# Routing spread over steps 10 to 21, scatters and gathers over consecutive steps, no weighting in step 54

**Profiler page.** The page is one execution under the profiler, slowest core; times in us unless marked ns, Lnnn a source line. Parts: engine busy times, 40 slices in busy tenths (PEclk is TensorE's granted clock), DMA queues, the critical chain, the costliest instruction groups (busy, mean ns, idle before and its releaser), DMA issues. The chain is left out here.

```text
span 2542.3 us, 41619 instructions
## 1 busy us (share of the span) xinstructions
PE 2121.4 (83%) x12906; PEld 1573.5 (62%) x12906; DVE 1882.2 (74%) x2557; ACT 1944.0 (76%) x3638; POOL 1971.4 (78%) x1394
## 2 busy tenths in 40 slices
PE   6787767988889888888888888888888898888994
PEld 3555545666666666666666566666666676667762
DVE  3999987887877787776877788777777778785211
ACT  6888866887887878888787978878788887776342
POOL 4999988777988779886889769887798878894312
PEclk8898788998999989998999989999899989999996
DMA  5444435665566656566566655665566666665762
GB/s 174 165 159 162 152 119 192 206 211 174 190 222 201 191 194 207 182 215 181 190 205 210 195 184 185 220 212 179 188 209 201 209 197 195 201 203 170 217 198 67
DMA packets 325644, 478.42 MB, mean 188 GB/s; under 512 B 32024, under 2 KB 207408, under 8 KB 325424
## 3 DMA queue, kind: packets, MB, share of 16 engines
q1 hardware_dynamic: 317232, 458.97, 56.7%
q0 software_dynamic: 8192, 16.79, 2.1%
HBM read 445.82 MB, written 29.83 MB: 187 GB/s over the span
## 5 line engine op out<-in xcount | busy, mean ns | idle before, releaser
L1102 POOL TENSOR_TENSOR state<-state,rows_bc 128x1024 f32<-128x1024 f32 x512 | 1204.5, 2360 | 122.0 <-DVE last L1291 107.2
L663 PE MATMUL y_acc<-ident,state 128*128 128x128 f32 x4096 | 572.2, 286 | 125.2 <-POOL state L1102 124.7
L663 PEld LDWEIGHTS y_acc<-ident,state 128*128 128x128 f32 x4096 | 489.9, 148 | 179.7 <-POOL state L1102 152.9
L1283 DVE TENSOR_TENSOR_SCAN state<-decay,last,drive 128x512 f32<-128x512 f32 x400 | 501.5, 1274 | 108.0 <-ACT decay L852 52.6
L1283 DVE TENSOR_TENSOR_SCAN state<-decay,drive 128x512 f32<-128x512 f32 x400 | 477.7, 1215 | 90.1 <-ACT decay L852 74.0
L1091 POOL TENSOR_TENSOR drive<-dtu,rows_bc 128x512 f32<-128x512 f32 x288 | 367.8, 1277 | 74.8 <-DMA rows_bc<-bc_rows 70.4
L805 PE MATMUL scratch<-xsT,w 128*128 128x128 f32 x2704 | 403.1, 293 | 0.0
L805 PEld LDWEIGHTS scratch<-xsT,w 128*128 128x128 f32 x2704 | 337.6, 196 | 88.5 <-issue 88.5
L840 ACT ACTIVATE decay<-dt,a_neg 128x512 f32<-128x512 f32 x512 | 361.4, 713 | 20.3 <-POOL dt L1109 19.2
L1260 DVE TENSOR_TENSOR drive<-dtu,rows_bc 128x512 f32<-128x512 f32 x512 | 348.9, 681 | 3.2 <-DMA rows_bc<-bc_rows 0.3
L696 PE MATMUL scratch<-xnT,in_u 128*128 128x512 f32 x512 | 270.4, 677 | 58.5 <-DVE place L1345 32.6
(11 more groups left out here) (153 smaller groups left out, 2981.8 us busy)
## 6 DMA issues: line engine op xcount, KB each, us to landing
rows_bc<-bc_rows SPq DMA_DIRECT2D x512, 512.0 KB, 4.4
w<-in_W SPq DMA_DIRECT2D x522, 256.0 KB
xs<-x_sorted SPq DMA_DIRECT2D x184, 64.0 KB, 3.9
y_sorted<-ys SPq DMA_DIRECT2D x88, 128.0 KB, 3.9
rows_bc<-in_W SPq DMA_DIRECT2D x30, 256.0 KB
xn<-in_x SPq DMA_DIRECT2D x8, 512.0 KB, 7.7
res<-in_x SPq DMA_DIRECT2D x8, 512.0 KB, 6.3
out<-x SPq DMA_DIRECT2D x8, 512.0 KB, 5.2
```

The costliest lines, as they stand in the source:

```text
L663: mm = pe.matmul(y_acc[:, i, h * P:(h + 1) * P], state[:, k % 4, h, i * P:(i + 1) * P], ident[:], start=False, stop=(n == N - 1), is_trans ...
L1102: pool.tensor_tensor(state[:, k % 4], state[:, k % 4], rows_bc[:, row(q, k), 1:2, :].to_broadcast([P, NH, CH]), ALU.mult).then_inc(product ...
L1283: dve.tensor_tensor_scan(state[:, k % 4, h, :], decay, drive, last[:, n, h:h + 1] if s % NC else 0.0, ALU.mult, ALU.add).then_inc(scan_rea ...
```

**Starting point.**

| | before |
|---|---|
| median of 3 runs | 2549.82 us (2549.61 to 2551.94) |
| profiled execution, its time / its span | 2544.19 us / 2542.3 us |
| TensorE busy | 2121.4 us, 83% |
| VectorE busy | 1882.2 us, 74% |
| ScalarE busy | 1944.0 us, 76% |
| GpSimd busy | 1971.4 us, 78% |
| granted TensorE clock, mean | 0.921 |

**Computes.**

```python
# x: (8, 1024, 128) float32; 8 batches, each handled as one unit of work
x = layernorm(x + (res + mamba(xn, f_...) + flip(mamba(flip(xn), b_...))))    # d_inner 256, 16 states, scan over 1024 steps
# mixture of experts: 8 experts, hidden size 512, the best 2 for each token
gate_logits = x @ Wg + bg
top_vals, top_idx = jax.lax.top_k(gate_logits, 2)
w = jax.nn.softmax(top_vals, axis=-1)
combine = jnp.sum(one_hot(top_idx, 8) * w[..., None], axis=-2)
h = einsum('td,edh->eth', xf, W0) + b0
g = silu(einsum('td,edh->eth', xf, W1) + b1)
y = einsum('eth,ehd->etd', h * g, W2) + b2
out = einsum('te,etd->td', combine, y)
x = layernorm(x + out)
```

**Patch.** The routing's parts move to later and separate steps. The transposes stay at step 10; the logits go from step 11 to 12; the choice of the best two, done in one piece after step 12, becomes a first best after step 14 and a second best after step 15; the rank matmul goes from step 13 to 17; the exponential of the gap (ratio) goes to step 18; the slots, which followed the rank's take in one piece, are cut off it and follow step 19; the shares go from step 13 to 21. The 16 scatters go from steps 16 to 30 (mostly two in each even step) to steps 20 to 30 (two in the even steps, one in the odd ones, 20 and 30 excepted in part). The 16 gathers go from steps 41 to 56 to steps 41 to 51. The third weighting goes from step 54 to 52, the second mix tile from 58 to 59, the statistics of the final norm from 59 to 60 and their follow-ups by a step, with root and Newton step both at 62.

```diff
--- before.py
+++ after.py
@@ -52,14 +52,15 @@
 B_TURN, DTU_TURN = 9, 15
 EARLY_U = 14
 NEXT_TURN = {29: 0, 30: 1, 45: 2, 46: 3}
-ROUTE = {12: ("best", 0), 13: ("comb", 0)}
-ROUTE_TILES = {10: [("x1T", 0), ("x1T", 1)], 11: [("logits", 0)], 13: [("rank", 0)]}
-WEIGH = {46: 0, 50: 1, 54: 2, 58: 3}
-MIX = {51: 0, 58: 1}
+ROUTE = {14: ("best", 0), 15: ("best", 1), 19: ("slots", 0), 21: ("comb", 0)}
+RATIO = 18
+ROUTE_TILES = {10: [("x1T", 0), ("x1T", 1)], 12: [("logits", 0)], 17: [("rank", 0)]}
+WEIGH = {46: 0, 50: 1, 52: 2, 58: 3}
+MIX = {51: 0, 59: 1}
 NORMS = {
     6: [("stats", -1, 1)], 7: [("spread", -1, "mid")], 8: [("root", -1, "mid"), ("newton", -1, "mid")], 9: [("apply", -1, 1)],
-    59: [("stats", 2, 0), ("stats", -2, 2)], 60: [("spread", 0, "ends")], 61: [("root", 0, "ends")],
-    62: [("newton", 0, "ends")], 63: [("apply", -2, 2)], 2: [("apply", 1, 0)],
+    60: [("stats", 2, 0), ("stats", -2, 2)], 61: [("spread", 0, "ends")], 62: [("root", 0, "ends"), ("newton", 0, "ends")],
+    63: [("apply", -2, 2)], 2: [("apply", 1, 0)],
 }
 
 
@@ -72,8 +73,8 @@
     return table
 
 
-SCATTER = spread_out(16, 17, 18, 18, 20, 20, 22, 22, 24, 24, 26, 26, 28, 28, 30, 30)
-GATHER = spread_out(41, 42, 42, 44, 44, 46, 46, 48, 50, 50, 52, 52, 54, 54, 56, 56)
+SCATTER = spread_out(20, 20, 21, 22, 22, 23, 24, 24, 25, 26, 26, 27, 28, 28, 29, 30)
+GATHER = spread_out(41, 42, 42, 43, 44, 44, 45, 46, 46, 47, 48, 48, 49, 50, 50, 51)
 SP_EVENTS = {1: ("store", -3), 12: ("res_load", 0), 52: ("xn_load", 2)}
 UNIT_STARTS = (36, 41, 47, 52, 57, 63, 68, 73, 79, 84, 89, 95)
 AROUND = (32,) + UNIT_STARTS + (100,)
@@ -164,8 +165,8 @@
     events = [("row_load", *at(k + 3))]
     if local == N - 1:
         events.append(("uc0", *following))
-    if ROUTE.get(k - 1, ("",))[0] == "best":
-        decays.insert(1, ("ratio", -1))
+    if k == RATIO:
+        decays.append(("ratio", -1))
     decays[1:1] = [e for e in NORMS.get(k, []) if e[0] == "root"]
     if (k + 2) % N in TURNED:
         decays[1:1] = [("decay1", *at(k + 2)), ("turned_drive", *at(k + 2))]
@@ -1345,11 +1346,14 @@
                 dve.scalar_tensor_tensor(place[:], begins[:].rearrange("p (o e) -> p o e", o=1).to_broadcast([P, BLK, E]),
                                          float(P), bank[:, 0:BLK * E].rearrange("p (i e) -> p i e", i=BLK),
                                          ALU.mult, ALU.add).then_inc(scratch_free[nth % BANKS], 1)
+
+            def tiles_of(b, q):
+
+                bank_wait(dve, TILE_NO[b, ("rank", -1, 0, 0)])
                 link(dve.tensor_tensor(passed[:], tile_no[:].rearrange("p (i o) -> p i o", o=1).to_broadcast([P, TILES, E]),
                                        ends[:].rearrange("p (o e) -> p o e", o=1).to_broadcast([P, TILES, E]), ALU.is_ge))
                 link(dve.tensor_reduce(expert_f[:], passed[:], AX_X, ALU.add))
                 dve.tensor_scalar(expert[:, q % 2, :], expert_f[:], float(E - 1), None, ALU.min)
-                bank_wait(dve, nth)
                 dve.tensor_tensor(first[:], first[:], place[:], ALU.mult)
                 link(dve.tensor_tensor(second[:], second[:], place[:], ALU.mult))
                 dve.tensor_reduce(slots_f[:, 0, :], first[:], AX_X, ALU.add)
@@ -1365,11 +1369,13 @@
                 link(dve.tensor_reduce(vmax[:], mask[:], AX_X, ALU.max))
                 link(dve.tensor_tensor(mask[:], mask[:], spread_over(vmax), ALU.is_equal))
 
-            def best_two(b):
+            def best_one(b):
                 left_wait(dve, b, ("logits", -1, 0, 0))
                 link(dve.tensor_tensor(logits[:], logits[:], bg[:].rearrange("p (o e) -> p o e", o=1)
                                           .to_broadcast([P, BLK, E]), ALU.add))
                 first_best(b, logits, m1, first)
+
+            def best_two(b):
                 link(dve.scalar_tensor_tensor(work[:], first[:], NEG, logits[:], ALU.mult, ALU.add))
                 first_best(b, work, m2, second)
                 dve.tensor_tensor(gap[:], m2[:], m1[:], ALU.subtract).then_inc(gap_ready, 1)
@@ -1417,7 +1423,9 @@
                                                     gate[:, s % 2, 2 * g:2 * g + 2, :], ALU.mult)
                         ins.then_inc(gated, 1)
                     elif name == "best":
-                        best_two(b)
+                        (best_two if arg[0] else best_one)(b)
+                    elif name == "slots":
+                        tiles_of(b, q)
                     elif name == "comb":
                         shares(q)
                 if b == 0:
```

**Forecast.** The kernel was taken to be bound by waits in the ordered queues. Per iteration 11.5 us saved less 5 us lost on GpSimd is 6.5 us, times seven iterations 45 us, giving 2505 us, range 2468 to 2542.

**Effect.** Slower: a run takes 3.0% more time than it did.

The changed kernel took 2622.3 us (median of 4 runs, 2613.12 to 2637.03) against 2549.72 us (4 runs, 2541.89 to 2551.94): the ratio is 1.0296, with a 95% interval of 1.024 to 1.0352. The forecast was 2505 us.

The account below looks back on a forecast made before the run.

Parts of the forecast that it names:

- the saving: Steps 12 to 15: routing costs about 15.3 us per iteration, of which some 11 to 12 us should go.
- Without routing, the four steps cost 15.3 us less, and part of that is waiting that will go.: Steps 12 to 15: 31.2 us with routing, 15.9 us without; beyond 8 us of VectorE work, waits should mostly go.
- The 8 us of VectorE work stays, in steps where VectorE has slack, and 3 to 4 us of it remain visible.: Steps 14 to 21: VectorE's routing operations, estimated 8 us per iteration, mostly hidden, with 3 to 4 us still visible.
- Crowded scatters and gathers lose 5 us an iteration.: GpSimd, steps 20 to 30 and 41 to 51: ten moved operations at 1.26 us, 12.6 us, 5 us counted lost.
- The later norm is worth a microsecond at most.: Later final norm, with the third weighting out of the SiLU session: a microsecond at most, either way.
- The tail should hardly move.: The tail, which has no scans and no routing, was expected to keep nearly its time.
- The rival to slower, at 2587 us: VectorE's 8 us wholly visible, 7.3 us saved, 12.6 us lost on GpSimd: 5.3 us lost seven times; slower given 0.11.

**Why the prediction was wrong.**

The forecast was 2505 us, a gain of 45 us; measured were 2622.3 us, a loss of 72.6 us. Two steps failed. One made the loss, the other is why there was no gain to set against it.

The main cause of the loss: the change took the routing's small VectorE operations out of a stretch in which GpSimd stood idle and put them beside GpSimd's multiplies, which hold them until they end. A comparison or multiply of 64 elements a partition with both inputs in SBUF took 0.22 us beside an idle GpSimd, and up to 2.28 us beside its 2.36 us state multiply. Four lines of the changed kernel show it, each run eight times, seven of them beside a busy GpSimd (six for the last line): one multiply by the priorities has a mean of 2.02 us (0.48 before, where one of the eight was held), one comparison 1.86 us (0.22), the scan over 8 counts 1.82 us (0.17), the scalar add of the shares 2.34 us (1.74, since it was held before too). VectorE's busy time rose by 58.1 us with the same 2557 instructions. With the routing and scatters moved alone, the kernel took 2592.8 us against 2545.1, 47.7 us more. With the operations that can be held replaced by reduces of the same size (0.22 us each beside the same GpSimd work; the routing's values left out), that kernel took 2530.0 us, and the kernel before with the same replacement 2525.3 us: 4.7 us apart. About 43 of the 47.7 us are the held operations.

The Trainium skill, "SBUF — State Buffer", section "Who interferes with whom", states the rule: VectorE and GpSimd share one pair of ports; a VectorE operation with two SBUF inputs contends with a GpSimd operation that reads SBUF, a scalar or cast form in a two-port mode contends with GpSimd as well, and who comes first has the ports for its whole instruction. The traces agree on the two inputs, on the scalar form and on the order, in the cases at hand. In the iteration that was read line by line the held operations end 0.02 to 0.21 us behind GpSimd's instruction, those of 64 elements 0.08 us behind, while reduces beside a busy GpSimd take 0.22 us. An input in PSUM in place of one in SBUF spares the operation: VectorE's 128x512 drives took 0.66 to 0.70 us and its scans 1.19 to 1.28 us beside GpSimd's multiplies and away from them alike, and in the changed kernel with reduces the operation that adds the begins to the ranks in PSUM took 0.22 us in all seven cases beside a GpSimd multiply. For the cast no run shows it: it always stood beside an idle GpSimd (0.17 us).

The second failed step is the saving. The prediction took the 15.3 us by which steps 12 to 15 were longer than four steps without routing for the routing's cost, 7.3 us of it waiting. The waiting was not the routing's: with the routing's parts moved away, VectorE stood idle 5.6 us in steps 13 and 14, where it had stood 5.9 us, since TensorE's results that were due behind the logits (a turned drive, an expert's hidden tile) now came too late instead. The 8.9 us that the two steps gave back are the 8.9 us of operations that left them. With the held operations replaced by reduces in both kernels, the one with routing and scatters moved took 2530.0 us and the one without the move 2525.3 us: there was no gain of 45 us to be had.

Point by point:

- "Without routing, the four steps cost 15.3 us less, and part of that is waiting that will go." Wrong, as said: nearly all of the 15.3 - 8 = 7.3 us of waiting stayed (VectorE's idle time in steps 12 to 15 went from 9.1 to 8.4 us). That steps 13 and 14 gave back 8.9 us an iteration looks like a hit and is none, for it is the work that moved to later steps. The wait for the logits was real (3.9 us on average), but not what the kernel was bound by.
- "The 8 us of VectorE work stays, in steps where VectorE has slack, and 3 to 4 us of it remain visible." This is the step that made the loss. The operations' 8 us was a fair size (8.9 us measured), but in the new steps they took 17.6 us. The prediction carried the operations' durations from beside an idle GpSimd to beside a busy one. In the steps that got the pieces of the routing the kernel took 14.8 us more an iteration; with the reduces these same steps (15, 16, 18, 20, 22) took 24.6 us instead of 36.2. The slack was read from VectorE's row alone, where GpSimd's row beside it (56.19 of 59.55 us) was the warning. It was taken as a reason to fear for the scatters only.
- "Crowded scatters and gathers lose 5 us an iteration." Too much. For the scatters, the routing's move without holds is level with before. For the gathers the mechanism was right, VectorE waited 5.0 instead of 1.2 us in the three steps for the drive that GpSimd makes: the three steps behind the first gathers lost 4.6 us, and steps 56 to 62 gave back 3.9 us in the change, 2.7 us with the norms at their old steps. Gathers and weightings together are 9.6 us of the whole kernel (2602.4 against 2592.8 us), and the intervals of the two overlap.
- "The later norm is worth a microsecond at most." Wrong in size. With root and Newton step in one step, GpSimd's Newton step came late, ScalarE waited 1.43 us for it in the iteration read, TensorE then stood 3.20 us for GpSimd's multiply (1.15 us with the norms at their old steps), its granted clock was 0.63 instead of 1.00 in the stretch behind, and eight matmuls there took 5.31 instead of 3.60 us; steps 1 and 2 took 3.9 us more. With the old tables of the norms the kernel took 2602.4 us instead of 2619 to 2622.
- "The tail should hardly move." It grew from 229.9 to 238.1 us, and to 236.6 us with routing and scatters alone: GpSimd waits 27.1 us for the slots of the last batch there, where it waited 20.8 us, which fits the rank standing behind more expert tiles on TensorE there; no run tested that.
- The rival to slower, at 2587 us, had the right sign, but by luck: it rested on a full 12.6 us an iteration for scatters and gathers, which was far too much, and did not have the held operations.

What stays open: whether spreading the routing would gain anything with the scatters left at their old steps. Without held operations, steps 25, 31 and 32, where scatters stand closer, take 17.0 us with the routing and scatters moved and 15.2 us without the move, which cancels what the routing's own steps save; no run separated the two, since the scatters need the slots.

**What to carry to other kernels.**

An operation's duration belongs to the company it ran in: before moving small VectorE work with two SBUF inputs (or a scalar form), look at GpSimd's row at the new place, and count the rest of GpSimd's multiply for each operation that starts beside one. A stall on another engine can be the cheapest place for such work, even if it looks like the worst. Reduces and operations with an input in PSUM were not held in any of these runs. And before counting a wait as saved, look at what the engine would wait for next: removing the 4.32 us wait for the logits left 6.10 us for TensorE in the same step.

**What the runs showed of the hardware that was not expected.**

- A held operation shows in the profile as busy, not as waiting. Same count of instructions and 58.1 us more busy time is its mark, and a longest duration ten times the shortest for one line (2.29 and 0.23 us for the multiply by the priorities).
- A chain of held operations pays again and again, since GpSimd starts its next multiply in between: 1.07, 2.28 and 0.94 us in one chain, each ending 0.08 us after another GpSimd multiply. Where GpSimd had nothing to start, the next operations ran free: after the 2.10 us comparison the multiply took 0.23 us, with GpSimd idle.
- The scalar add of 8 elements, with one SBUF input, was held 3.06 us, longer than any GpSimd multiply. It began at 1281.15 during an indirect scatter and ended at 1284.21, behind the multiply that followed the scatter:

```profile
1280.77 1.01 POOL L1171 DMA_INDIRECT x_sorted<-x,slots  x1 [0.17 <-DVE state L1284]
1281.81 2.37 POOL L1103 TENSOR_TENSOR state<-state,rows_bc 128x1024 f32<-128x1024 f32 x1
```

```profile
1281.15 3.06 DVE L1387 TENSOR_SCALAR wsum<-ratio 128x8 f32<-128x8 f32 x1
```

- A scatter did not hold an operation with two SBUF inputs. The multiply of the shares, right behind, began 0.14 us after the next scatter and took 0.17 us, as for all eight batches in the change; beside GpSimd multiplies, in the kernel before, it took 0.94 us or more for seven of the eight:

```profile
1284.34 1.01 POOL L1171 DMA_INDIRECT x_sorted<-x,slots  x1 [0.17 <-issue]
```

```profile
1284.48 0.17 DVE L1389 TENSOR_TENSOR weight<-weight,ratio 128x8 f32<-128x8 f32 x1
```
